# Two LSTM scans on one core: four steps to a PSUM bank, x products and bias summed ahead, and one transpose and one sum for all four gates of a half

## The diff under test

`EARLY` and the round-wise x products go. A half has two PSUM banks. A bank holds the gates of four steps (`V`), step u on rows 8u to 8u + 7 of each column tile. Ahead of these four steps PE writes into the bank, for all four at once, the bias (three bf16 rows times a row of ones, `bias_product`) and the x products (x and `Wx` now in two fp16 parts each, `x_product`, a quarter of them behind each step's products with h); the products with h are then added in place. For this the h of step u stands in columns 8u to 8u + 7 of `H[:, u]`, with zeros before it, and PE loads 8, 16, 24 or 32 columns of it. Nothing is seeded from SBUF any more, and PE waits neither for `tr_a` nor for `tr_b`. Three fours of the second half stand between the two waits for h in place of two (`BETWEEN`).

DVE makes one transpose of 256 columns and one sum of 32 for each half. The weights and the bias of g are doubled beforehand, sigmoid of i and f is written with tanh, so ACT makes one tanh for the three gates g, i and f and one sigmoid for o; the products become (tanh + 1) x g or c, and c is kept doubled, in SBUF. POOL prepares the two fp16 parts of x for four steps at a time. Ahead of the loop there are new steps: sums of squares of x for its scale (ACT), the largest value of `Wx` too (DVE), doubling (POOL), the parts of `Wx` (ACT and DVE) in the place of the fp32 `Wh`, the parts of the bias (DVE) and their way through 12 small DMAs (SP).

The diff, cut to its core; most removed lines stand in the functions printed above and are left out here:

```diff
-EARLY = 3
+V = 4
+VB = V * B
+BETWEEN = 3
+SUMS = NC * B
...
+            for k in range(NC):
+                pool.wait_ge(s["amaxk"], k + 1)
+                nc.gpsimd.tensor_scalar(g_cols(stage, k), g_cols(stage, k), 2.0, None, ALU.mult).then_inc(s["dbl"], 1)
+            for k in range(NC):
+                pool.wait_ge(s["amaxk"], NC + k + 1)
+                nc.gpsimd.tensor_scalar(g_cols(wx_sb, k), g_cols(wx_sb, k), 2.0, None, ALU.mult).then_inc(s["dbl"], 1)
...
+            with pool.Fori(0, ROUNDS) as r:
+                for v in range(2):
+                    done = pool.snap(r * 2 + (v + 1))
+                    pool.wait_ge(s["xw"], done)
+                    pool.wait_ge(s["xh"], pool.snap(r * 2 + (v + 2)))
+                    parts_of_x(xt_ahead[:, :, bass.ds(r * UB + v * VB, VB)], v, pool.snap(r * 2 + (v + 3)))
...
+            def bias_product(half, buf):
                 for j in range(NJ):
+                    nc.tensor.matmul(half.banks[buf][Q * j:Q * (j + 1), 0:GA * Q], ONES[:], BR[:, j, half_cols(half)],
+                                     start=True, stop=False, skip_group_check=True)
+
+            def x_product(half, buf, k, part):
+                for j in range(NJ):
+                    last = nc.tensor.matmul(half.banks[buf][Q * j:Q * (j + 1), 0:GA * Q], XH[:, buf, k, :],
+                                            wx16[:, k, part, j, half_cols(half)], start=False, stop=False, skip_group_check=True)
                 return last
+            def h_product(half, buf, u, k, part):
+                rows = 2 * B * (u + 1)
+                    last = nc.tensor.matmul(half.banks[buf][Q * j:Q * j + rows, 0:GA * Q], H[:, u, k, 0:rows],
+                                            w16[:, part, k, j, half_cols(half)], start=False,
                                             stop=(k == NC - 1 and part == 1), skip_group_check=True)
                 return last
 
+            x_order = [(half, k, part) for half in (first, second) for k in range(NC) for part in range(2)]
+            of_first = [(k, part) for k in first.ks for part in range(2)]
+            of_second = [(k, part) for k in second.ks for part in range(2)]
+            in_between, rest = of_first[:BETWEEN], of_first[BETWEEN:]
...
+            with pe.Fori(0, ROUNDS) as r:
+                for v in range(2):
+                    for u in range(V):
+                        now = pe.snap(r * U + (v * V + u + 1))
+                        pe.wait_ge(s["h_a"], now)
+                        for k, part in of_first:
+                            h_product(first, v, u, k, part)
+                        for k, part in in_between:
+                            h_product(second, v, u, k, part)
+                        pe.wait_ge(s["h_b"], now)
+                        for k, part in of_second:
+                            last = h_product(first, v, u, k, part)
+                        last.then_inc(s["gates_a"], 1)
+                        for k, part in rest + of_second:
+                            last = h_product(second, v, u, k, part)
+                        last.then_inc(s["gates_b"], 1)
+                        if u == 0:
+                            pe.wait_ge(s["xh"], pe.snap(r * 2 + (v + 2)))
+                            bias_product(first, 1 - v)
+                            bias_product(second, 1 - v)
+                        for half, k, part in x_order[4 * u:4 * u + 4]:
+                            last = x_product(half, 1 - v, k, part)
+                        if u == V - 1:
+                            last.then_inc(s["xw"], 1)
...
+            for n in range(SUMS):
+                piece = slice(n * T, (n + 1) * T)
+                if n >= 8:
+                    act.wait_ge(s["sq"], n - 7)
+                nc.scalar.activation(junk[:, n % 8, :], x_all[:, piece], ACT.Square, accum_out=sums[:, n:n + 1]).then_inc(s["sq"], 1)
+            act.wait_ge(s["amaxall"], 1)
+            nc.scalar.activation(root[:], amaxall[:, 1:2], ACT.Sqrt).then_inc(s["root"], 1)
...
+            for k in range(NC):
+                act.wait_ge(s["dbl"], NC + k + 1)
+                act.wait_ge(s["lo"], k + 1)
+                act.wait_ge(s["cond"], k + 2)
+                for j in range(NJ):
+                    last = nc.scalar.activation(wx16[:, k, 0, j, :].rearrange("p (gc i) -> p gc i", i=Q),
+                                                tile_cols(wx_sb, k, j, 0, NG), ACT.Copy, scale=sc[:])
+                last.then_inc(s["hi"], 1)
...
+                with act.Fori(0, ROUNDS) as r:
+                        nc.scalar.activation(first.tanhs, first.pre_gif.rearrange("p (n m) -> p n m", n=3), ACT.Tanh,
+                                             scale=half_scale).then_inc(s["g_a"], 1)
+                        act.wait_ge(s["pre_a"], now)
+                        nc.scalar.activation(first.sig_o[:], first.pre_o, ACT.Sigmoid, scale=scale).then_inc(s["o_a"], 1)
                         act.wait_ge(s["c_a"], now)
-                        nc.scalar.activation(first.tanh_c, first.c, ACT.Tanh).then_inc(s["tc_a"], 1)
+                        nc.scalar.activation(first.tanh_c, first.c, ACT.Tanh, scale=0.5).then_inc(s["tc_a"], 1)
+                        nc.scalar.activation(second.tanhs, second.pre_gif.rearrange("p (n m) -> p n m", n=3), ACT.Tanh,
+                                             scale=half_scale).then_inc(s["g_b"], 1)
+                        act.wait_ge(s["pre_b"], now)
+                        nc.scalar.activation(second.sig_o[:], second.pre_o, ACT.Sigmoid, scale=scale).then_inc(s["o_b"], 1)
                         act.wait_ge(s["c_b"], now)
+                        nc.scalar.activation(second.tanh_c, second.c, ACT.Tanh, scale=0.5).then_inc(s["tc_b"], 1)
...
+                nc.vector.tensor_reduce(amaxk[:, NC + k:NC + k + 1], wx_sb[:, k, :], AX.X, ALU.max, apply_absolute_value=True).then_inc(s["amaxk"], 1)
...
+            def transposed(half, v, cols):
+                lo, hi = cols
+                return nc.vector.transpose(GT[:, lo:hi, :].rearrange("p g n -> p (g n)"), half.banks[v][:, (lo - half.at) * Q:(hi - half.at) * Q])
+
+            def both_parts(dst, u, cols):
+                lo, hi = cols
+                at = 2 * B * u
+                return nc.vector.tensor_tensor(by_unit(dst), GT[:, lo:hi, at:at + B], GT[:, lo:hi, at + B:at + 2 * B], ALU.add)
+            def multiply(half):
+                return nc.vector.scalar_tensor_tensor(half.products, half.i_f, 1.0, half.g_c, ALU.add, ALU.mult)
+            def new_c(half):
+                return nc.vector.scalar_tensor_tensor(half.c, half.products[:, 1, :], 0.5, half.products[:, 0, :], ALU.mult, ALU.add)
...
+            with dve.Fori(0, ROUNDS) as r:
+                for v in range(2):
+                    for u in range(V):
+                        now = dve.snap(r * U + (v * V + u + 1))
+                        if u == 0:
+                            dve.wait_ge(s["xadd"], dve.snap(r * 2 + (v + 1)))
+                        dve.wait_ge(s["gates_a"], now)
+                        transposed(first, v, first.gates).then_inc(s["tr_a"], 1)
+                        dve.wait_ge(s["tr_a"], now)
+                        both_parts(first.pre, u, first.gates).then_inc(s["pre_a"], 1)
+                        dve.wait_ge(s["gates_b"], now)
+                        transposed(second, v, second.gates).then_inc(s["tr_b"], 1)
+                        dve.wait_ge(s["g_a"], now)
+                        multiply(first).then_inc(s["pr_a"], 1)
+                        dve.wait_ge(s["tr_b"], now)
+                        both_parts(second.pre, u, second.gates).then_inc(s["pre_b"], 1)
+                        dve.wait_ge(s["pr_a"], now)
+                        new_c(first).then_inc(s["c_a"], 1)
+                        dve.wait_ge(s["g_b"], now)
+                        multiply(second).then_inc(s["pr_b"], 1)
+                        dve.wait_ge(s["o_a"], now)
+                        dve.wait_ge(s["tc_a"], now)
+                        high_h(first, u).then_inc(s["hi_a"], 1)
+                        whole_h(first, v, u).then_inc(s["hi_a"], 1)
+                        dve.wait_ge(s["pr_b"], now)
+                        new_c(second).then_inc(s["c_b"], 1)
+                        dve.wait_ge(s["hi_a"], dve.snap(r * (2 * U) + (2 * (v * V + u) + 2)))
+                        low_h(first, v, u).then_inc(s["h_a"], 1)
+                        dve.wait_ge(s["o_b"], now)
+                        dve.wait_ge(s["tc_b"], now)
+                        whole_h(second, v, u).then_inc(s["hi_b"], 1)
+                        high_h(second, u).then_inc(s["hi_b"], 1)
+                        dve.wait_ge(s["hi_b"], dve.snap(r * (2 * U) + (2 * (v * V + u) + 2)))
+                        low_h(second, v, u).then_inc(s["h_b"], 1)
+            dve.wait_ge(s["xadd"], 2 * ROUNDS + 2)
```

(40 more changed lines are left out.)

379 lines of the change are left out of this document (140 added, 239 removed).

## The program it belongs to

```
xW = einsum('ntd,dg->ntg', x, Wx) + b
def step(carry, xw_t):
    prev_h, prev_c = carry
    a = xw_t + prev_h @ Wh
    i = sigmoid(a[:, :H]); f = sigmoid(a[:, H:2*H])
    o = sigmoid(a[:, 2*H:3*H]); g = tanh(a[:, 3*H:])
    next_c = f * prev_c + i * g
    next_h = o * tanh(next_c)
    return ((next_h, next_c), next_h)
```

## The kernel as it stood

| what | us |
|---|---|
| three timed runs: median (lowest to highest) | 8657.73 (8655.79 to 8659.25) |
| span of the profiled execution, first to last instruction | 8652.0 |
| PE busy in it | 7642.7 (88%) |
| DVE busy in it | 6743.4 (78%) |
| ACT busy in it | 3536.3 (41%) |
| POOL busy in it | 569.1 (7%) |
| transposes of DVE (L555), both LSTMs | 2748.2 |
| matmuls with h (L371), both LSTMs | 5002.7 |

### Profiler output for the unedited kernel

How to read it: one execution, slowest core, us unless ns; L and a number is a source line. 1 busy time by engine, 2 the same in 40 slices (tenths; PEclk the granted TensorE clock), 3 DMA queues, 4 the chain that set the end, 5 groups by cost and what they waited for, 6 DMA issues and landing times. The chain is left out here.

```text
span 8652.0 us, 400132 instructions
## 1 busy us (share of the span) xinstructions
PE 7642.7 (88%) x161068; PEld 4218.0 (49%) x161068; DVE 6743.4 (78%) x44271; ACT 3536.3 (41%) x17511; POOL 569.1 (7%) x2117
## 2 busy tenths in 40 slices
PE   1899999999999999999984999999999999999998
PEld 1455555555555555555432555555555555555555
DVE  7777777777777777777677777777777777777777
ACT  4344444444444444444443444444444444444443
POOL 4000000000000000000011000000000000000000
PEclk5999999999999999999997999999999999999999
DMA  2000000000000000000001000000000000000001
GB/s 94 0 0 0 0 0 0 0 0 0 0 0 0 0 0 0 0 0 0 0 0 41 0 0 0 0 0 0 0 0 0 0 0 0 0 0 0 0 0 39
DMA packets 36420, 37.71 MB, mean 4 GB/s; under 512 B 10272, under 2 KB 26656, under 8 KB 36384
## 3 DMA queue, kind: packets, MB, share of 16 engines
q1 hardware_dynamic: 36384, 37.25, 1.3%
HBM read 28.85 MB, written 8.39 MB: 4 GB/s over the span
## 5 line engine op out<-in xcount | busy, mean ns | idle before, releaser
L371 PE MATMUL q_PA<-scratch,q_H 128*8 128x256 f16 x32768 | 1250.5, 273 | 39.2
L371 PE MATMUL p_PA<-scratch,p_H 128*8 128x256 f16 x32768 | 1251.2, 273 | 38.2
L371 PE MATMUL p_PB<-scratch,p_H 128*8 128x256 f16 x32768 | 1250.8, 273 | 0.0
L371 PE MATMUL q_PB<-scratch,q_H 128*8 128x256 f16 x32768 | 1250.2, 273 | 0.0
L555 DVE STREAM_TRANSPOSE p_GT<-p_PA 128x64 f32<-128x64 f32 (+1 forms) x3072 | 706.9, 255 | 506.3 <-PE p_PA L371 465.3
L555 DVE STREAM_TRANSPOSE q_GT<-q_PA 128x64 f32<-128x64 f32 (+1 forms) x3072 | 707.5, 255 | 504.9 <-PE q_PA L371 464.1
L371 PEld LDWEIGHTS p_PA<-scratch,p_H 128*8 128x8 f16 x32768 | 614.6, 85 | 587.2 <-DVE p_H L577 520.0
L371 PEld LDWEIGHTS q_PA<-scratch,q_H 128*8 128x8 f16 x32768 | 614.0, 85 | 588.1 <-DVE q_H L577 521.4
L371 PEld LDWEIGHTS p_PB<-scratch,p_H 128*8 128x8 f16 x32768 | 796.6, 87 | 98.7
L371 PEld LDWEIGHTS q_PB<-scratch,q_H 128*8 128x8 f16 x32768 | 796.0, 87 | 99.1
L365 PE MATMUL p_PA<-p_XP,p_SEL 128*128 128x256 bf16 x3075 | 512.5, 275 | 306.8 <-DVE p_GT L555 289.3
(11 more groups left out here) (181 smaller groups left out, 11583.5 us busy)
## 6 DMA issues: line engine op xcount, KB each, us to landing
scratch<-in_x_dram SPq DMA_DIRECT2D x8, 1024.0 KB, 5.3
out_dram<-xa SPq DMA_DIRECT2D x16, 512.0 KB, 5.9
xb<-in_L_cond_Wx_dram SPq DMA_DIRECT2D x8, 384.0 KB, 7.1
xb<-in_L_cond_Wh_dram SPq DMA_DIRECT2D x8, 384.0 KB, 7.2
xa<-in_L_cond_Wx_dram SPq DMA_DIRECT2D x8, 384.0 KB, 5.9
xa<-in_L_cond_Wh_dram SPq DMA_DIRECT2D x8, 384.0 KB, 5.9
xb<-in_L_cond_Wx_dram SPq DMA_DIRECT2D x8, 128.0 KB, 6.8
xb<-in_L_cond_Wh_dram SPq DMA_DIRECT2D x8, 128.0 KB, 7.1
```

Of the source, the lines that this page charges most:

```text
L371: last = nc.tensor.matmul(bank[Q * j:Q * j + 2 * B, 0:(hi - lo) * Q], H[:, u % 2, k, :], w16[:, part, k, j, lo * Q:hi * Q], start=False, s ...
```

## Expected

It took one step's chain to bound the kernel: PE's second half-sum, DVE's queue and a tail. Span 8652.0 - 225 (step) + 48 (setup) = 8475, with the timed median 5.7 above the span, gave 8480 us; range 8310 to 8670.

## On the chip

Faster: a run takes 2.6% less time than it did.

The changed kernel takes 8428.82 us (median of 4 runs, 8427.76 to 8429.12) against 8657.29 beside it: a ratio of 0.9736, 95% interval 0.9722 to 0.975. That is 228 us less; forecast were 8480, in a range of 8310 to 8670. Its profiled execution spans 8426.8 us, 225.2 less than before.

The account below looks back on a forecast made before the run.

Parts of the forecast that it names:

- The chain: Loop step: the first half's h, held by ACT's order, and the 44 matmuls behind it set the step.
- A step of 3.73: New loop step, first transpose to first transpose: 3.73 us against 3.84, 0.11 less, 2048 times, 225 us.
- PE's start: PE starts 0.05 after the first half's low part of h; other end 0.21, the sum then 328 us higher.
- the second transpose: DVE's transpose of 256 columns for the second half: 0.45, from 0.60 to 1.05; ends 0.43 and 0.55.
- The tanh of c: ACT's tanh of c, now read from SBUF: taken as 0.20; its bounds -75 to +20 us.
- The second half's slack: The second half's h is ready at 2.82, PE's 28 matmuls end at 3.07, so waiting for it costs nothing.
- The setup: Ahead of both loops: 24 us more each, 48 us together; ends 25 and 80.
- The reductions: Setup: four more reductions, with ACT's 16 sums of squares beside them, taken as 22 us in place of 9, 13 more.
- The small DVE instructions: Setup: the chain of small DVE instructions grows by a root and the bias, about 3 us.
- The gain is not eaten: Rival: PE starts at 0.21 or the transpose takes 0.50; step 3.83 to 3.89, 8690 to 8810 us; chance 0.16.
- The second half sets the step: Rival: with the first half's h 0.19 earlier, the second half's chain gives a 3.53 step, 8070 us; chance 0.07.
- The clock stayed up: Rival: PE's rests drop the clock to 1.2 GHz; 11140 us if all steps, 8750 if a tenth; chance 0.07.

Follow-up runs that it names:

- e2: Changed kernel with ACT making the second half's tanh of three gates ahead of the first half's tanh of c: 8206.22 us, ratio 0.9481.
- e1: Changed kernel with BETWEEN = 2 in place of 3, so 40 matmuls, not 44, between the first half's h and the first transpose: 8320.48 us, ratio 0.9612.
- e4: Changed kernel with each DVE transpose of 256 columns made as two of 128, the sum left whole: 8683.2 us, ratio 1.0032.
- e5: Changed kernel with one more matmul a step, of 128 zero weight columns, behind the x products: 8429.2 us, ratio 0.9739.
- e6: Changed kernel with one more matmul a step, of 128 zero weight columns, among the 44 on the path: 9075.95 us, ratio 1.0485.
- e3: Changed kernel with DVE making the first half's h ahead of the second half's product, its low part ahead of the second new c: 8309.02 us, ratio 0.96.
- e7: Changed kernel without the loop's x products, except the last group of four matmuls in every fourth step: 8427.55 us, ratio 0.9736.
- e8: On top of e2, DVE's wait for the tanh of c written before that for the sigmoid of o, both halves: 8069.8 us, ratio 0.9324.
- e10: Changed kernel with POOL's subtraction for the low parts of x waiting for the next step's h: 8398.33 us, ratio 0.9708.

## Looking back

### Why the prediction was right

**The chain.** Right in each link it named: ACT's tanh of three gates directly behind its tanh of c (2021.93 behind 2021.81), DVE's second product waiting for it, the first half's h behind that, PE 0.05 after the low part (2022.66 to 2022.71), no gap before the second 16, the transpose 0.66 after these. e2 shows the hold by ACT's queue, e1 the matmuls, e4 both transposes on the path. No run undoes the other parts of the change by themselves (the seeds, one tanh for three gates), so what each of them is worth is reckoned, not shown.

**The sizes.** A step of 3.73 was forecast, an ordinary one takes 3.70. From PE's start on the working holds to a hundredth (1.43 forecast, 1.43 measured); the 0.03 lies ahead of it, in small terms: the second transpose 0.442 for 0.45, new c 0.16 for 0.17, the second tanh of three gates 0.173 for 0.19. The tanh of c took 0.18, not 0.20, and that changed nothing, since the next tanh started 0.12 behind it where 0.11 had been worked out. The 0.03, more exactly 0.028, is 57 us, and two other misses stand beside it. POOL's subtraction beside DVE's sum costs 0.11 in one step of eight, 28 us: I had looked at POOL's three instructions only for when they end, not for what runs beside them. And the mean before was 3.850, where I had taken 3.84 and put the rest down to the turns of the loop. A turn costs only 0.016, in one step of eight; most of the rest are the two steps of over 11, whose wait stood in the earlier trace rows (6.6 for POOL's `xa`). That is 21 us. So 225 + 57 - 28 + 21 = 275, with rounding the 276 measured, which is the miss of the forecast (the 4 us more of setup are made up for by the median of the timed runs, which lies 2.0 above the span, not 5.7). That one miss takes back half of another is luck.

**The second half's slack.** Its h was put at 2.82 after the transpose; it ends at 2.84, and PE could start at 2.89. The wait after the tanh of c took 0.10, which I had priced at 0.035 from rows where one semaphore was waited for; that the second product started 0.05 earlier than forecast hid most of it. It cost nothing, as PE is there only at 3.04.

**PE's start.** The choice of 0.05 was right. The reason held only in part: e5 has the wide matmul before it and starts at 0.05 all the same. It is the rest that hides the change of tiling, and the 0.21 of the earlier trace rows was taken just behind busy seeds: three seeds from 2025.89 at 0.11 each, and the 0.105 of e6 behind them, give PE's start at 2026.32 without any regard to h.

**The setup.** 48 forecast, 52 measured, but not by its terms. The reductions took 9 more, not 13. The way from the maximum to POOL's reduction over partitions took 6.9 where it was 0.13: POOL's last doubling, and then 5.60 in which it waits for nothing shown. That was not forecast; before, POOL had idled 6.87 ahead of the same instruction, which would have covered it. The second setup has 5.79 at the same place. POOL's first instruction with two inputs behind that reduction comes late too: in the changed kernel after 6.83 of rest, which the setup hides; before, it was the first sum of h into x, and gave the steps of over 11. So the change brought one pause of POOL onto the path and took another off it. What the pauses are was not tried. The small DVE instructions added 0.9, not 3; the low parts and what follows 8.9, not 8, and here SP's small loads, put at nothing, have a share: PE's first matmuls wait for the bias until 226.38, ACT's parts of `Wx` stand behind PE and begin after a wait of 2.60, and DVE's, behind ACT's, after one of 1.40.

**The rivals.** The gain is not eaten (the transpose is 0.45, PE's start 0.05). The second half sets the step only in e3, where the first half's h was moved ahead. The clock stayed up in every run of the changed kernel, and at PE's 54% in e7; what can send an execution to the lower level all the same stays open. The Trainium skill's "TensorE: Matmul & The Clock Gate", section "A second HAM failure mode: psum-queue depth-cycling", tells of a kernel whose short pauses between groups made the clock swing; the changed loops, at 1.00 with rests of 1.34, do not show that.

### What to carry to other kernels

When an engine stops being the bound, redraw one step as a chain and ask of each wait what stands ahead of it in its queue: here the order of two instructions on ACT and of two waits on DVE was worth 359 us, more than the 228 of the change itself. Write the wait that comes last first, as e8 does, so that the instruction itself carries it. Before you put a mean down to the turns of a loop, look for single long steps: a row with one long wait, as in the earlier trace rows, can be one. Work on an idle engine need not be free, as e10 shows: look at what it runs beside, not only at when it is due.

### What was not expected of the hardware

- Two waits on one DVE instruction: 0.10 from ACT's end to its start, 0.035 with the late one on the instruction itself (e2; the second half in e8).
- A POOL subtraction of 64 columns lengthens a DVE sum of 32 from 0.20 to 0.31 (e10).
- A change between column tiles and full-width matmuls: 0.105 each way between busy groups, 0 after a rest of 1.12 (e5, e6).
- A DVE transpose of 256 columns takes 0.45; two of 128 back to back 0.515 (e4).
- PE at 54% of a loop, resting 1.78 us at a time, kept 2.4 GHz (e7).
- POOL's reduction over partitions started 5.60 and 5.79 behind POOL's instruction before it, and the first instruction with two inputs came 6.83 behind the reduction; cause open (changed kernel).
